# Local layers of a small transformer: two feed-forward banks, v and turned heads in the ps_turn banks, another order of work, and batches written out

## The chip, the cores and the metric

The kernel runs on one core of a Trainium2 chip. A core has five engines that each execute their own list of instructions in order and wait for one another through semaphores: PE (matrix products), DVE (vectors), ACT (activations), POOL (GpSimd) and SP, which here only issues DMA transfers. The metric is the time of the whole program in microseconds (us); the median of three runs before the change is 1653.35 us.

## The reference

The input x has 4 sequences of 1024 tokens with 128 features. `reference()` computes two residual parts, each scaled by a modulation that comes from a small condition vector:

```python
h = _layernorm(x) * (1 + ca) + sa
x = x + ga * attention(h)            # 16 heads of 8 features, full softmax over 1024 keys
h = _layernorm(x) * (1 + cb) + sb
x = x + gb * local_layers(h)         # 2 layers
```

One local layer works on its own copy of x (`shift_token` takes the upper 64 features from the token before):

```python
h = shift_token(x)
q, k, v = split(h @ wqkv)                     # 8 heads of 64 features
q, k = rotary(l2norm(q) * qs, l2norm(k) * ksc)
o = softmax(8 * q @ k.T, over own window of 64 and the one before, causal) @ v
x = x + o @ wo
h = layernorm(shift_token(x)) * lg + lb       # over 128 features
a, g = split(h @ w1 + b1)                     # 341 features each
x = x + (a * gelu(g)) @ w2 + b2
```

Everything is in float32, apart from bfloat16 parts in the first attention.

## The kernel before, in words

The program has four phases, one after the other. `prep_phase` turns x, takes the layer norm and projects q, k, v. `attention_phase` does the full attention: for each of 4 batches and 4 groups of 4 heads, PE multiplies q and k twice, once so that DVE can take row maxima (L610) and once for ACT's exponentials (L582), and then the values (L686). `finish_attention_phase` divides, projects and normalises. `transformer_phase` does the two local layers.

In `attention_phase` each engine has its own function `batch(b)`. The first and the last batch are written out; the batches between run in a hardware loop (`Fori`) on SP, ACT and PE (batches 1 and 2), and on POOL and DVE the loop covers batches 0 to 2. In a loop, waits compare with register values.

`transformer_phase` has 64 tiles (two layers of 32 tiles of 128 tokens) and 16 chunks (of 512 tokens, four tiles). The order is written by hand: a list of slots s, and in each slot every engine runs a fixed list of steps, each for the tile s - offset or, once in four slots, for the chunk whose offset fits. `tile(s, 2)` is the tile that entered two slots ago; `chunk(s, 8)` gives a chunk only in every fourth slot. An engine executes its list strictly in order, so a step that waits holds all behind it.

A tile's way: `project_v` and `project_qk` (PE), `square_qk` (ACT), `sum_norms` (DVE), `invert_norms` (ACT), `unit_qk` (DVE: a Newton step, then q and k scaled to unit length), `rope` (POOL: four operations per tile), `turn_qk` (PE transposes), `keep_qk` (ACT copies k and q, L1265 and L1266), `similarity` (PE, masks first), `shift_sims` (DVE), `exponentials` (ACT), `turn_probs` (PE), `keep_probs` (ACT), `weigh_values` (PE), `divide_heads` (DVE), `turn_heads` (PE), `keep_heads` (ACT). SP sends each tile's v to the neighbour's half of v_mix.

A chunk's way, once its four tiles are through: `project_out` (PE), `add_out` (DVE), `centre` (PE), `square_mid` (ACT), `keep_centred` (DVE copy, L1441), `variance` (PE), `root_mid` (ACT: Ln, then Exp), `norm_mid` (DVE: a Newton step for the inverse root and the product, four operations, L1447 to L1456), `scale_mid` (ACT, L1301), three `gate` products (PE) each copied by `keep_gate` (ACT, L1309), `gelu` (ACT, with a table load before and one after, L1315 to L1317), three `linear` products (PE), each followed by `gated_hidden` (DVE, L1462), `project_down` (PE), `add_down` (DVE). `shift` (DVE, two copies, L1371) writes the shifted input of the next chunk.

PSUM has eight banks of 512 floats. q and k have two (ps_qk), the transposes of q/k and of the probabilities share two (ps_turn), the similarities and the weighed values share two (ps_sim), v and the turned heads share one (ps_vo), and all products of a chunk share one (ps_mid), so each of them waits until the one before has been read.

## Time and profile before

| | before |
|---|---|
| runs, median (lowest to highest) | 1653.35 us (1653.08 to 1655.29) |
| the profiled execution, its own time | 1655.98 us |
| its span | 1654.1 us |
| PE busy | 1431.1 us (87%) |
| DVE busy | 1278.8 us (77%) |
| ACT busy | 1122.8 us (68%) |
| POOL busy | 569.4 us (34%) |

The span runs from the first to the last instruction on the engines; the profiled execution's own time is 1.88 us longer. A busy share is an average over phases with different limits, so the sections below are read by stage. The attention lies from about 75 to 749 us, the local layers from about 802 us to the end. A row of the order of time says when an instruction (or a row of like ones) started, how long it took, and in brackets how long its engine had been idle before and which instruction released it.

### The profile page before, as it was taken

What the parts mean: (1) busy time and instruction counts of PE and PEld (TensorE: products, weight loads), DVE (VectorE), ACT (ScalarE), POOL (GpSimd) and SP (SyncE); (2) the same over time, 40 slices, a digit from 0 to 9 for tenths busy, and PEclk for the clock granted to TensorE, in tenths of its full rate; (3) what the DMA queues carried; (4) which work ended last, traced back from release to release, by engine and by line L of the source; (5) the groups of instructions that cost most, each with busy time, mean ns of one, the idle gap of its engine ahead of it and who ended that gap; (6) DMA issues with size and microseconds to landing.
All of it is one profiled execution on the core that took longest, in us unless ns stands there. A gap on an engine that the chain in (4) does not pass through costs nothing. (4 is left out here: it accounts for less than half of the span.)

```text
span 1654.1 us, 30523 instructions
## 1 busy us (share of the span) xinstructions
PE 1431.1 (87%) x10974; PEld 604.1 (37%) x10974; DVE 1278.8 (77%) x1505; ACT 1122.8 (68%) x1957; POOL 569.4 (34%) x476
## 2 busy tenths in 40 slices
PE   6679999999899999985677998888898888899875
PEld 3212222222122222211244555555555555555542
DVE  4579999999899999934478777777877777877843
ACT  3518888888788888885455666665566665566643
POOL 3303000000000000001376665656656656556510
PEclk9859999999999999997799999999999999999996
DMA  3951111111111110004011010100100100101001
GB/s 102 283 178 33 33 34 34 33 34 33 35 34 33 34 33 14 15 20 108 13 31 23 21 27 21 27 21 21 27 21 21 27 21 20 27 21 27 21 7 45
DMA packets 47772, 66.70 MB, mean 40 GB/s; under 512 B 9828, under 2 KB 21262, under 8 KB 47502
## 3 DMA queue, kind: packets, MB, share of 16 engines
q1 hardware_dynamic: 47629, 64.78, 14.5%
q8 instruction: 92, 1.51, 0.4%
q14 instruction: 51, 0.41, 0.1%
HBM read 24.26 MB, written 23.07 MB: 29 GB/s over the span
## 5 line engine op out<-in xcount | busy, mean ns | idle before, releaser
L610 DVE TENSOR_REDUCE row_max<-ps_max 128x1 f32<-128x1024 f32 x512 | 603.3, 1220 | 37.8 <-PE ps_max L645 33.7
L582 ACT ACTIVATE probs<-ps_score 128x512 f32<-128x512 f32 x1024 | 528.7, 604 | 89.3 <-PE ps_score L672 89.1
L645 PE MATMUL ps_max<-k_stack,q_stack 48*128 48x512 bf16 x1024 | 351.7, 399 | 11.5 <-PEq L84 7.0
L672 PE MATMUL ps_score<-q_stack,k_stack 51*128 51x512 bf16 x1024 | 310.3, 386 | 35.7 <-ACT probs L582 24.6
L686 PE MATMUL ps_out<-probs,v_slots 128*16 128x512 f32 x2048 | 273.6, 601 | 0.0
L1531 POOL TENSOR_TENSOR turned<-unit,table 128x1024 f32<-128x1024 f32 x64 | 156.5, 2445 | 301.1 <-DVE unit L1396 301.1
L672 PEld LDWEIGHTS ps_score<-q_stack,k_stack 51*128 51x128 bf16 x1024 | 76.3, 94 | 364.0 <-ACT probs L582 320.1
L506 POOL TENSOR_TENSOR max_parts<-zeros,row_max 128x16 bf16<-128x16 f32 x32 | 7.3, 230 | 581.6 <-DVE row_max L610 581.6
L1535 POOL TENSOR_TENSOR turn_sin<-unit,table 128x512 f32<-128x512 f32 x128 | 175.0, 1388 | 0.0
L1539 POOL TENSOR_TENSOR turned<-turned,turn_sin 128x1024 f32<-128x1024 f32 x64 | 151.8, 2371 | 5.0
L1276 ACT ACTIVATE probs_t<-ps_turn 128x1024 f32<-128x1024 f32 x64 | 65.6, 1025 | 102.9 <-PE ps_turn L1112 102.7
L1073 PE MATMUL ps_qk<-wqkv,shifted 128*128 128x512 f32 x256 | 127.5, 621 | 4.2 <-DVE unit L1396 4.2
L1462 DVE SCALAR_TENSOR_TENSOR hidden<-ps_mid,b,hidden 128x512 f32<-128x512 f32 (+1 forms) x48 | 35.8, 747 | 102.5 <-ACT hidden L1316 72.6
L645 PEld LDWEIGHTS ps_max<-k_stack,q_stack 48*128 48x128 bf16 x1024 | 75.0, 94 | 107.6 <-DVE row_max L610 97.8
L1249 ACT ACTIVATE f_squares<-ps_qk 128x1024 f32<-128x1024 f32 x64 | 65.3, 1021 | 68.9 <-PE ps_qk L1073 68.9
L1271 ACT ACTIVATE f_probs<-f_probs 128x1024 f32<-128x1024 f32 x64 | 67.8, 1060 | 65.2 <-DVE f_probs L1409 65.2
L1126 PE MATMUL ps_sim<-v_mix,probs_t 128*64 128x65 f32 x1024 | 72.7, 224 | 28.7 <-DVE f_probs L1409 26.9
L1376 DVE TENSOR_REDUCE norms<-f_squares 128x16 f32<-128x1024 f32 x64 | 77.6, 1213 | 20.7 <-ACT f_squares L1249 20.7
L1112 PE MATMUL ps_turn<-identity,f_probs 128*128 128x128 f32 x512 | 67.3, 274 | 26.0 <-ACT q_t L1266 26.0
L1405 DVE TENSOR_REDUCE top<-ps_sim 128x8 f32<-128x1024 f32 x64 | 77.9, 1217 | 10.4 <-PE ps_sim L1100 10.0
L1168 PE MATMUL ps_mid<-mid_h,w 128*128 128x512 f32 (+1 forms) x96 | 56.3, 669 | 34.0 <-ACT mid_h L1301 25.3
L1112 PEld LDWEIGHTS ps_turn<-identity,f_probs 128*128 128x128 f32 x512 | 57.3, 141 | 68.4 <-issue 68.4
(159 smaller groups left out, 2186.7 us busy)
## 6 DMA issues: line engine op xcount, KB each, us to landing
v_mix<-v_aug SPq DMA_DIRECT2D x128, 130.0 KB, 2.3
...
q_stack<-max_rows SPq DMA_DIRECT2D x128, 3.0 KB
...
```

Of the source, the lines that this page charges most:

```text
L582: nc.scalar.activation(probs[:, n % RING, h], ps_score[slot % BANKS][:, :], ACT.Exp, scale=ATT_SCALE).then_inc(bank_read, 1)
L610: nc.vector.tensor_reduce(row_max[:, c, q, h:h + 1], ps_max[k % 2][:, :, :].rearrange("p a k -> p (a k)"), AX.X, ALU.max).then_inc(max_tak ...
L645: mm = nc.tensor.matmul(ps_max[k % 2][:, half, :], t["q_stack"][rows, 2 * j + pair, q * P:(q + 1) * P], t["k_stack"][rows, 2 * j + pair, h ...
L672: nc.tensor.matmul(ps_score[slot % BANKS][:, :], t["k_stack"][rows, 2 * j + pair, k * P:(k + 1) * P], t["q_stack"][rows, 2 * j + pair, c * ...
L686: mm = nc.tensor.matmul(ps_out[32 * h:32 * h + VW, :], t["v_slots"][:, j, k, h, :], probs[:, n % RING, h], start=(k == 0), stop=(k == KT - 1))
L1073: mm = nc.tensor.matmul(ps_qk[:, w * INNER:(w + 1) * INNER], own_rows(n), wqkv[:, n // LAYER, w * INNER:(w + 1) * INNER], start=True, stop ...
L1112: mm = nc.tensor.transpose(ps_turn[:, h * P:(h + 1) * P], probs[:, n % 2, h, :], t["identity"][:, :])
L1376: nc.vector.tensor_reduce(norms[:, n % 2, :], squares[:, :].rearrange("p (h d) -> p h d", d=LD), AX.X, ALU.add).then_inc(normed_in, 1)
L1405: nc.vector.tensor_reduce(top[:, n % 2, :].rearrange("p (h a) -> p h a", a=2), sims, AX.X, ALU.max).then_inc(top_ready, 1)
L1531: nc.gpsimd.tensor_tensor(a_out, x, cos.broadcast_to((P, 2, LH, LD)), ALU.mult).then_inc(rope_step, 1)
L1535: nc.gpsimd.tensor_tensor(b_out[:, :, :, d:d + LD // 2], x[:, :, :, e:e + LD // 2], sin[:, :, :, d:d + LD // 2].broadcast_to((P, 2, LH, LD ...
L1539: nc.gpsimd.tensor_tensor(turned[:, n % 2, :], turned[:, n % 2, :], turn_sin[:, :], ALU.add).then_inc(rotated, 1)
```

## The change

In `attention_phase` the five `Fori` loops become Python loops, so that all four batches are written out. The hunk for SP stands for all five.

In `transformer_phase` ps_vo and ps_mid go. The two banks become ps_a and ps_b, both for the chunk's products; v goes to the second bank of ps_turn, the turned heads to its first. `shift` moves from DVE to SP and becomes two DMA transfers of 64 partitions; its semaphore becomes two, by parity. The Newton step is rewritten: ACT makes half the squared guess (`mid_half`, a third operation in `root_mid`), DVE's first step multiplies the variance by it in PSUM in place, the second and third make the product with the centred values read from ps_b. The sign that this leaves is undone by `minus_g`, the negated gain. `keep_centred` goes. The waits on PE change with the banks, and the lists of steps of PE, ACT and DVE get another order; POOL's stays.

```diff
@@ -482,7 +483,7 @@
                         fill_stack(sp, t, b + 1, j)
 
             batch(0, first=True)
-            with sp.Fori(1, B - 1) as b:
+            for b in range(1, B - 1):
...
-        mid_c = sb("mid_c", [P, CH])
+        mid_n = sb("mid_n", [P, CH])
+        minus_g = sb("minus_g", [P, DEPTH])
         mid_sq = sb("mid_sq", [P, CH])
+        mid_half = sb("mid_half", [P, CH])
         mid_h = sb("mid_h", [P, CH])
...
-        ps_vo = ctx.enter_context(nc.psum_tensor("ps_vo", [P, INNER], F32))
-        ps_mid = ctx.enter_context(nc.psum_tensor("ps_mid", [P, CH], F32))
+        ps_a = ctx.enter_context(nc.psum_tensor("ps_a", [P, CH], F32))
+        ps_b = ctx.enter_context(nc.psum_tensor("ps_b", [P, CH], F32))
+        ps_o, ps_v = ps_turn[:, 0:INNER], ps_turn[:, INNER:]
+        ps_gate, ps_linear = (ps_a, ps_b, ps_a), (ps_b, ps_a, ps_b)
...
+            def shift(c):
+                l, b, par, at = place(c)
+                src = layer_buffers(l)[0]
+                if l:
+                    sp.wait_ge(x_out, c - (NCH - 1))
+                after(sp, qk_done, TPC * (c - 1))
+                for lo in (0, 64):
+                    first = par * CH + (lo == 0)
+                    sp.dma_start(shifted[lo:lo + 64, c % 2, :], src[lo:lo + 64, b, first:first + CH]
+                                 ).then_inc(shift_ready[c % 2], 16)
+
+            shift(0)
             for n in range(TILES):
+                if n % TPC == 1 and n // TPC + 1 < CHUNKS:
+                    shift(n // TPC + 1)
...
-                    pe.wait_ge(shift_ready, n // TPC + 1)
-                after(pe, v_kept, n)
-                after(pe, heads_kept, n - 4)
-                nc.tensor.matmul(ps_vo[:, :], own_rows(n), wqkv[:, n // LAYER, 2 * INNER:], start=True, stop=True
+                    c = n // TPC
+                    pe.wait_ge(shift_ready[c % 2], 32 * (c // 2 + 1))
+                after(pe, turn_kept, n - 1)
+                if n == 1:
+                    pe.wait_ge(v_kept, 1)
+                nc.tensor.matmul(ps_v, own_rows(n), wqkv[:, n // LAYER, 2 * INNER:], start=True, stop=True
...
+                after(pe, heads_kept, n - 2)
+                if n < 3:
+                    after(pe, turn_kept, n)
+                    pe.wait_ge(v_kept, n + 2)
...
+                pe.wait_ge(v_kept, min(n + 4, TILES))
                 if n + 1 >= TILES:
+                    pe.wait_ge(heads_kept, n - 1)
...
-                pe.wait_ge(v_kept, min(n + 5, TILES))
-                if n + 4 >= TILES:
+                pe.wait_ge(probs_kept, min(n + 2, TILES))
+                if n + 1 >= TILES:
...
             def centre(c):
                 pe.wait_ge(mid_ready, c + 1)
-                nc.tensor.matmul(ps_mid[:, :], t["center"][:, :], x_mid[:, c % 2, 0:CH], start=True, stop=True
+                after(pe, hidden_ready, 3 * c)
+                nc.tensor.matmul(ps_b[:, :], t["center"][:, :], x_mid[:, c % 2, 0:CH], start=True, stop=True
                                  ).then_inc(mid_centred, 1)
 
             def variance(c):
                 pe.wait_ge(mid_squared, c + 1)
-                pe.wait_ge(mid_c_kept, c + 1)
-                nc.tensor.matmul(ps_mid[:, :], t["mean"][:, :], mid_sq[:, :], start=True, stop=True
+                nc.tensor.matmul(ps_a[:, :], t["mean"][:, :], mid_sq[:, :], start=True, stop=True
                                  ).then_inc(mid_var, 1)
 
             def gate(c, k):
                 at, width = HCH[k]
-                if k == 0:
+                if k < 2:
                     pe.wait_ge(mid_h_ready, c + 1)
                 else:
-                    pe.wait_ge(gate_kept, 3 * c + k)
-                nc.tensor.matmul(ps_mid[0:width, :], w1[:, place(c)[0], HID + at:HID + at + width], mid_h[:, :],
+                    pe.wait_ge(gate_kept, 3 * c + 1)
+                nc.tensor.matmul(ps_gate[k][0:width, :], w1[:, place(c)[0], HID + at:HID + at + width], mid_h[:, :],
                                  start=True, stop=True).then_inc(gate_done, 1)
 
             def linear(c, k):
                 at, width = HCH[k]
-                if k == 0:
-                    pe.wait_ge(gate_kept, 3 * c + 3)
+                if k < 2:
+                    pe.wait_ge(gate_kept, 3 * c + 2 + k)
                 else:
-                    pe.wait_ge(hidden_ready, 3 * c + k)
-                nc.tensor.matmul(ps_mid[0:width, :], w1[:, place(c)[0], at:at + width], mid_h[:, :],
+                    pe.wait_ge(hidden_ready, 3 * c + 1)
+                nc.tensor.matmul(ps_linear[k][0:width, :], w1[:, place(c)[0], at:at + width], mid_h[:, :],
...
             for s in SLOTS:
+                if tile(s, 2) is not None:
+                    turn_qk(tile(s, 2))
+                if chunk(s, 8) is not None:
+                    project_out(chunk(s, 8))
+                if chunk(s, 9) is not None:
+                    variance(chunk(s, 9))
+                if chunk(s, 10) is not None:
+                    gate(chunk(s, 10), 2)
+                if chunk(s, 11) is not None:
+                    linear(chunk(s, 11), 1)
+                if tile(s, 0) is not None:
+                    project_v(tile(s, 0))
+                if tile(s, 2) is not None:
+                    similarity(tile(s, 2))
                 if tile(s, 3) is not None:
                     turn_probs(tile(s, 3))
-                if chunk(s, 10) is not None:
-                    linear(chunk(s, 10), 0)
-                if tile(s, 2) is not None:
-                    similarity(tile(s, 2))
-                if chunk(s, 8) is not None:
-                    centre(chunk(s, 8))
                 if chunk(s, 11) is not None:
                     linear(chunk(s, 11), 2)
                 if tile(s, 0) is not None:
                     project_qk(tile(s, 0))
+                if chunk(s, 9) is not None:
+                    gate(chunk(s, 9), 0)
+                if chunk(s, 8) is not None:
+                    centre(chunk(s, 8))
                 if chunk(s, 11) is not None:
                     project_down(chunk(s, 11))
                 if chunk(s, 10) is not None:
-                    linear(chunk(s, 10), 1)
-                if chunk(s, 8) is not None:
-                    variance(chunk(s, 8))
-                if chunk(s, 9) is not None:
-                    gate(chunk(s, 9), 0)
+                    linear(chunk(s, 10), 0)
                 if tile(s, 4) is not None:
                     turn_heads(tile(s, 4))
                 if tile(s, 3) is not None:
                     weigh_values(tile(s, 3))
                 if chunk(s, 9) is not None:
                     gate(chunk(s, 9), 1)
-                if tile(s, 1) is not None:
-                    turn_qk(tile(s, 1))
-                if chunk(s, 9) is not None:
-                    gate(chunk(s, 9), 2)
-                if tile(s, -1) is not None:
-                    project_v(tile(s, -1))
-                if chunk(s, 7) is not None:
-                    project_out(chunk(s, 7))
...
                 act.wait_ge(mid_logged, c + 1)
                 nc.scalar.activation(mid_sq[:, :], mid_sq[:, :], ACT.Exp, scale=-0.5).then_inc(mid_rstd_ready, 1)
+                act.wait_ge(mid_rstd_ready, c + 1)
+                nc.scalar.activation(mid_half[:, :], mid_sq[:, :], ACT.Square, scale=ROOT_HALF).then_inc(mid_half_ready, 1)
...
-                nc.scalar.activation(mid_h[:, :], mid_c[:, :], ACT.Identity, scale=ln_g[:, l:l + 1],
+                nc.scalar.activation(mid_h[:, :], mid_n[:, :], ACT.Identity, scale=minus_g[:, l:l + 1],
...
             for s in SLOTS:
                 if tile(s, 3) is not None:
                     keep_probs(tile(s, 3))
                 if tile(s, 0) is not None:
-                    keep_v(tile(s, 0))
+                    square_qk(tile(s, 0))
+                if chunk(s, 9) is not None:
+                    keep_gate(chunk(s, 9), 0)
                 if chunk(s, 8) is not None:
                     square_mid(chunk(s, 8))
-                if chunk(s, 9) is not None:
-                    scale_mid(chunk(s, 9))
-                if tile(s, 0) is not None:
-                    square_qk(tile(s, 0))
+                if tile(s, 4) is not None:
+                    keep_heads(tile(s, 4))
                 if tile(s, 2) is not None:
                     exponentials(tile(s, 2))
                 if chunk(s, 9) is not None:
-                    keep_gate(chunk(s, 9), 0)
-                if tile(s, 4) is not None:
-                    keep_heads(tile(s, 4))
+                    keep_gate(chunk(s, 9), 1)
                 if tile(s, 0) is not None:
                     invert_norms(tile(s, 0))
-                if chunk(s, 9) is not None:
-                    keep_gate(chunk(s, 9), 1)
+                if tile(s, 1) is not None:
+                    keep_qk(tile(s, 1))
                 if chunk(s, 8) is not None:
                     root_mid(chunk(s, 8))
-                if tile(s, 1) is not None:
-                    keep_qk(tile(s, 1))
+                if tile(s, -1) is not None:
+                    keep_v(tile(s, -1))
                 if chunk(s, 9) is not None:
                     keep_gate(chunk(s, 9), 2)
                     gelu(chunk(s, 9))
+                if chunk(s, 8) is not None:
+                    scale_mid(chunk(s, 8))
...
-            def shift(c):
-                l, b, par, at = place(c)
-                src = layer_buffers(l)[0]
-                if l:
-                    dve.wait_ge(x_out, c - (NCH - 1))
-                after(dve, qk_done, TPC * (c - 1))
-                for lo in (0, 64):
-                    first = par * CH + (lo == 0)
-                    op = nc.vector.tensor_copy(shifted[lo:lo + 64, c % 2, :], src[lo:lo + 64, b, first:first + CH])
-                op.then_inc(shift_ready, 1)
...
-            def keep_centred(c):
-                dve.wait_ge(mid_centred, c + 1)
-
-                dve.wait_ge(mid_squared, c + 1)
+            def norm_mid(c):
+                dve.wait_ge(mid_half_ready, c + 1)
+                nc.vector.scalar_tensor_tensor(out=ps_a[:, :], in0=ps_a[:, :], scalar=EPS, in1=mid_half[:, :],
+                                               op0=ALU.add, op1=ALU.mult).then_inc(mid_step, 1)
+                dve.wait_ge(mid_step, 2 * c + 1)
                 after(dve, mid_h_ready, c)
-                nc.vector.tensor_copy(mid_c[:, :], ps_mid[:, :]).then_inc(mid_c_kept, 1)
-
-            def norm_mid(c):
-                dve.wait_ge(mid_rstd_ready, c + 1)
-
-                after(dve, linear_done, 3 * c)
-                nc.vector.scalar_tensor_tensor(out=mid_h[:, :], in0=mid_sq[:, :], scalar=-0.5, in1=mid_sq[:, :],
-                                               op0=ALU.mult, op1=ALU.mult).then_inc(mid_step, 1)
-                dve.wait_ge(mid_step, 3 * c + 1)
-                nc.vector.scalar_tensor_tensor(out=mid_h[:, :], in0=ps_mid[:, :], scalar=EPS, in1=mid_h[:, :],
-                                               op0=ALU.add, op1=ALU.mult).then_inc(mid_step, 1)
-                dve.wait_ge(mid_step, 3 * c + 2)
-                nc.vector.scalar_tensor_tensor(out=mid_sq[:, :], in0=mid_h[:, :], scalar=1.5, in1=mid_sq[:, :],
-                                               op0=ALU.add, op1=ALU.mult).then_inc(mid_step, 1)
-                dve.wait_ge(mid_step, 3 * c + 3)
-                nc.vector.tensor_tensor(mid_c[:, :], mid_c[:, :], mid_sq[:, :], ALU.mult).then_inc(mid_normed, 1)
+                nc.vector.scalar_tensor_tensor(out=mid_n[:, :], in0=ps_a[:, :], scalar=1.5, in1=mid_sq[:, :],
+                                               op0=ALU.subtract, op1=ALU.mult).then_inc(mid_step, 1)
+                dve.wait_ge(mid_step, 2 * c + 2)
+                nc.vector.tensor_tensor(mid_n[:, :], ps_b[:, :], mid_n[:, :], ALU.mult).then_inc(mid_normed, 1)
...
             for s in SLOTS:
+                if tile(s, 4) is not None:
+                    divide_heads(tile(s, 4))
+                if tile(s, 1) is not None:
+                    unit_qk(tile(s, 1))
                 if chunk(s, 11) is not None:
+                    gated_hidden(chunk(s, 11), 1)
                     gated_hidden(chunk(s, 11), 2)
-                if chunk(s, -1) is not None:
-                    shift(chunk(s, -1))
                 if chunk(s, 9) is not None:
                     norm_mid(chunk(s, 9))
+                if chunk(s, 8) is not None:
+                    add_out(chunk(s, 8))
+                if tile(s, 2) is not None:
+                    shift_sims(tile(s, 2))
                 if chunk(s, 10) is not None:
                     gated_hidden(chunk(s, 10), 0)
-                if chunk(s, 8) is not None:
-                    keep_centred(chunk(s, 8))
-                if tile(s, 2) is not None:
-                    shift_sims(tile(s, 2))
                 if tile(s, 0) is not None:
                     sum_norms(tile(s, 0))
                 if chunk(s, 11) is not None:
                     add_down(chunk(s, 11))
-                if tile(s, 3) is not None:
-                    divide_heads(tile(s, 3))
-                if tile(s, 0) is not None:
-                    unit_qk(tile(s, 0))
-                if chunk(s, 10) is not None:
-                    gated_hidden(chunk(s, 10), 1)
-                if chunk(s, 7) is not None:
-                    add_out(chunk(s, 7))
```

Left out are the declarations of semaphores, the renaming of banks in the steps that only read or write another bank (`project_out`, `project_down`, `square_mid`, `add_out`, `add_down`, `gated_hidden`, `keep_v`, `keep_heads`, `keep_gate`), and the one line that negates the gain.

## Rows read from the trace of the kernel before

**Rows 1.** Order of time, DVE, attention: start us, us, engine, line, operation, count.

```profile
149.12 11.87 DVE L610 TENSOR_REDUCE row_max<-ps_max 128x1 f32<-128x1024 f32 x10 [0.38 <-PE ps_max L645]
...
266.68 11.88 DVE L610 TENSOR_REDUCE row_max<-ps_max 128x1 f32<-128x1024 f32 x10 [0.38 <-PE ps_max L645]
...
605.41 11.88 DVE L610 TENSOR_REDUCE row_max<-ps_max 128x1 f32<-128x1024 f32 x10 [0.38 <-PE ps_max L645]
```

**Rows 2.** Order of time, PE, where the attention loop's second pass begins.

```profile
432.01 0.38 PE L672 MATMUL ps_score<-q_stack,k_stack 51*128 51x512 bf16 x1 [3.23 <-issue]
```

**Rows 3.** Order of time, POOL, local layers: first rope step of three tiles.

```profile
814.45 2.34 POOL L1531 TENSOR_TENSOR turned<-unit,table 128x1024 f32<-128x1024 f32 x1 [22.88 <-DVE unit L1396]
...
884.44 2.34 POOL L1531 TENSOR_TENSOR turned<-unit,table 128x1024 f32<-128x1024 f32 x1 [2.70 <-DVE unit L1396]
...
1571.00 2.36 POOL L1531 TENSOR_TENSOR turned<-unit,table 128x1024 f32<-128x1024 f32 x1 [4.26 <-DVE unit L1396]
```

**Rows 4.** Busy us by stage: length, PE, PEld, DVE, ACT, POOL, granted clock, DMA share, GB/s.

```profile
947.28:1143.41 196.13, 175.41 (x1624) 104.07 (x1624) 151.12 (x219) 122.11 (x189) 120.80 (x64) 1.00 0.10 23
...
1614.00:1654.10 40.10, 23.63 (x46) 9.36 (x46) 11.94 (x17) 12.63 (x18) 0.00 (x0) 0.64 0.17 47
```

**Rows 5.** Order of time, PE, one slot of the local layers.

```profile
1124.46 0.60 PE L1138 MATMUL ps_vo<-identity,heads 128*128 128x128 f32 x4
1125.88 0.24 PE L1126 MATMUL ps_sim<-v_mix,probs_t 128*64 128x65 f32 x1 [0.82 <-DVE f_probs L1409]
...
1126.97 1.09 PE L1081 MATMUL ps_turn<-identity,turned 128*128 128x128 f32 x8
1127.90 1.02 PE L1067 MATMUL ps_vo<-wqkv,shifted 128*128 128x512 f32 x2
1128.76 3.60 PE L1147 MATMUL ps_mid<-heads_t,wout 128*128 128x512 f32 x8
1132.19 1.04 PE L1112 MATMUL ps_turn<-identity,f_probs 128*128 128x128 f32 x8
1133.16 0.41 PE L1093 MATMUL ps_sim<-masks,identity_bf 64*64 64x512 bf16 x4
...
1134.37 1.12 PE L1153 MATMUL ps_mid<-x_mid,center 128*128 128x512 f32 x2
1135.34 1.88 PE L1073 MATMUL ps_qk<-wqkv,shifted 128*128 128x512 f32 x4
1137.06 1.10 PE L1159 MATMUL ps_mid<-mid_sq,mean 128*128 128x512 f32 x2
```

**Rows 6.** Order of time, ACT, then PE: gelu, copies of q/k, scaling; the waiting transposes.

```profile
1106.49 0.68 ACT L1309 ACTIVATE hidden<-ps_mid,b 85x512 f32<-85x512 f32 x1
...
1111.37 1.02 ACT L1276 ACTIVATE probs_t<-ps_turn 128x1024 f32<-128x1024 f32 x1
...
1142.46 0.58 ACT L1265 ACTIVATE k_t<-ps_turn 128x512 f32<-128x512 f32 x1
1142.94 0.59 ACT L1266 ACTIVATE q_t<-ps_turn 128x512 f32<-128x512 f32 x1
...
1148.41 0.81 ACT L1301 ACTIVATE mid_h<-mid_c,ln_b,ln_g 128x512 f32<-128x512 f32 x1 [2.13 <-DVE mid_c L1456]
...
1143.67 1.06 PE L1112 MATMUL ps_turn<-identity,f_probs 128*128 128x128 f32 x8 [1.19 <-ACT q_t L1266]
```

**Rows 7.** Order of time, DVE: Newton steps beside POOL, and in the tail.

```profile
1143.97 0.69 DVE L1450 SCALAR_TENSOR_TENSOR mid_h<-ps_mid,mid_h 128x512 f32<-128x512 f32 x1
1144.69 2.01 DVE L1453 SCALAR_TENSOR_TENSOR mid_sq<-mid_h,mid_sq 128x512 f32<-128x512 f32 x1
...
1583.38 0.69 DVE L1453 SCALAR_TENSOR_TENSOR mid_sq<-mid_h,mid_sq 128x512 f32<-128x512 f32 x1
```

**Rows 8.** The page's DMA issues: count, KB each, median us to landing.

```profile
v_mix<-v_aug SPq DMA_DIRECT2D x128, 130.0 KB, 2.3
```

**Rows 9.** Chain of waits that ended last: start us, us, what.

```profile
1626.47 2.09 PE ps_mid L1168 x2
```

42 lines of the change are left out of this document (22 added, 20 removed).

## Prediction

> **What bounds the kernel now.** I read the busy shares by stage first, then the order of time on each engine inside one stage, then the waits. The stage views name two long stages. In attention, DVE is the bound: the maxima follow one another with gaps of a few tenths, and half a group takes 117.56/6 = 19.59 us before the hardware loop is entered [rows 1]. Inside the loop the seventeen halves from 266.68 to 605.41 take 338.73, which is 5.70 more than 17 x 19.59 [rows 1]. One place makes most of it: PE stands still for 3.23 us with the releaser "issue", that is with no semaphore to wait for, at the point where the loop's second pass begins [rows 2]. The local layers are the other stage. From the ninth tile on they repeat every four tiles (one chunk): rope starts on POOL at 884.44 and 1571.00 bound 56 tiles, 686.56 us, so 14 chunk periods of 49.04 each [rows 3]. In that stage PE is busy 175.41 of 196.13 us, DVE 151.12, ACT 122.11, POOL 120.80 [rows 4]: PE is nearest to its limit, but the limit is order, not work. I price each PE step from its start to the next step's start in a slot without a stall [rows 5]: turned heads 0.60 (its row's duration, since a stall follows), values 1.09, turned q/k 0.93, v projection 0.86, output projection 3.43 (0.43 a matmul), turned probabilities 0.97, similarity 1.21, centring 0.97 (I take this for each of the eight single projections of a chunk), q/k projection 1.72. Four tiles are 4 x 7.38 = 29.5, one chunk's extra is 3.43 + 8 x 0.97 + 6 x 0.43 = 13.8: 43.3. PE therefore loses 5.7 of every 49.04 us to waits, at the single feed-forward bank and at ps_turn. 43.3 is the floor for any order.
>
> **The written-out batches.** All five engines lose their branch. I expect the 3.23 us halt and the slower matmuls behind it to go, with the 0.07 us that each half in the loop is longer: -5.7 [rows 1, 2]. The part before the loop, which is already straight code, shows the 19.59. Bounds: 0 (the halt comes back at another place) and -5.7.
>
> **The new order, slot by slot.** A slot is one tile; with s its number, every slot has one kind of chunk work by s mod 4. Times run from the slot's first instruction on PE (turned q/k of tile s-2). A copy on ACT that follows a matmul starts about 0.04 after its end, and PE starts 0.14 after an ACT copy ends: q_t ends at 1143.53, the transposes that waited begin at 1143.67 [rows 6]. In the new order v goes into the second bank of ps_turn, so its projection now waits for the copies of turned q/k: 1.09 for the transposes, two copies, 0.48 to the second's start and 0.59 [rows 6], so 2.36 at the earliest. Queued behind that wait on PE is the whole slot; only the chunk work placed ahead of it covers it.
>
> Slot 0 (output projection): 0.93 + 3.43 cover the copies entirely. 0.93 + 3.43 + 0.86 + 1.21 + 0.97 + 1.72 + 0.97 + 0.60 + 1.09 = 11.78, no stall; add_out on DVE (two passes like the PSUM step of rows 7, 0.69 each) ends at 6, before the centring at 9.1 asks for it.
>
> Slot 1 (variance, gates 0 and 1): v projection 2.36 to 3.22, similarity to 4.43. ACT is in root_mid: Ln, Exp and the added square, three passes over 128x512 at 0.69 (the gate copy's 0.68 [rows 6]), 2.11 to 4.18; only then keep_v, to 4.70, for which the turned probabilities wait: 4.84. Then 0.97 + 1.72 + gate 0.97 = 8.50. Beside it DVE does three Newton steps, 4.22 to 6.38, and ACT scales (0.81 [rows 6]) to 7.22 and copies the probabilities to 8.17, so the turned heads could go at 8.31; 0.19 of slack. Shift_sims, queued behind the Newton steps on DVE, ends at 8.8, before the values at 9.10. 8.50 + 0.60 + 1.09 + 0.97 = 11.16.
>
> Slot 2 (gate 2, linear 0): v projection at 2.55 (the copies stand behind invert_norms), keep_v to 4.19. The third gate copy to the end of the gelu and its two table loads is 1111.37 - 1106.49 = 4.88 [rows 6], so keep_probs runs 8.97 to 9.99 and the turned heads, which share ps_turn now, begin at 10.13. PE had finished linear 0 at 8.3: a stall of 1.8, the largest. 10.13 + 0.60 + 1.09 = 11.82.
>
> Slot 3 (linear 1 and 2, down): v at 2.43, similarity to 4.50, probabilities 5.47, linear 2 6.44, q/k 8.16, down (6 x 0.43) 10.74, heads and values 12.43.
>
> Sum 11.78 + 11.16 + 11.82 + 12.43 = 47.19 against 49.04: -1.85 a chunk, 14 chunks, -25.9. POOL does not stop it: rope now starts about 3 us into the next slot and takes 120.80/16 = 7.55 [rows 4], its result is asked for at that slot's end (11.2 to 12.4), with 0.6 to 1.8 us to spare. The first eight tiles have no chunk work. They run at 69.99/7 = 10.0 a slot [rows 3] because each tile must go round q/k, square, norms, rope, turn, copies; that loop gains the v projection (0.86) and loses the turned probabilities from it: 0.
>
> **Newton, copies and shift on DVE.** The third of the four old Newton steps reads only SBUF: it takes 2.01 us while POOL turns a tile, and 0.69 in the tail after POOL has finished. The second, with an input in PSUM, takes 0.69 beside the same POOL work [rows 7]. All three new steps have one PSUM input. I take 0.69 each; the first also writes PSUM, which no arithmetic row of DVE shows: bounds 0.69 and 2.01. [...] The shift copies become two transfers on SP. They are issued about three slots (over 30 us) before their use and land in some 2.3 us, as the v_mix transfers of the same size do [rows 8]; behind their waits on SP stand only v_mix transfers, used three slots later, and the waits (x_out of seven chunks ago, q/k of the chunk before last) are long past. So nothing in the steady state; DVE's saved time is already inside the walk. The first chunk's transfer is on the path: +1.0 (0 to 2.3). ACT gains one square a chunk, counted in slot 1.
>
> **The tail.** After the last rope nothing covers chunk 15's chain, and PE runs at half clock (0.64 granted over the last 40 us [rows 4], 2.09 for a gate [rows 9]). Two banks let gates 1 and 2 start without the copy before each (0.68 and two hand-overs, 0.75, twice) and linear 1 run under the gelu (as a gate, 2.09), and the centred copy (0.69 and its hand-over, 0.8) falls out: -4.4. Chunk 14 has the same links at full clock: about -2.6. Together -7.0; bounds 0 and -9.
>
> **Sum.** -5.7 - 25.9 + 1.0 - 7.0 = -37.6. The profiled execution took 1655.98 (span 1654.10 and 1.88 around it): 1618.4. It lay 2.63 above the median of 1653.35, so the median should come to 1615.7, say 1616.
>
> **Rivals.** (a) Less is lost than I think: ACT reaches the gelu sooner, and the 1.8 in slot 2 and the 0.4 in slot 1 close by three quarters. For it: ACT is only 62% busy. Against: its order is fixed, and the gelu stands ahead of keep_probs. Period 45.5, 24 less: 1592. (b) The four-tenant bank: q/k, v, probabilities and heads pass through ps_turn one after another, eight hand-overs between PE and ACT in a slot. ACT executes in order, and a copy that comes late for any other reason moves all that follows; 0.35 more in each slot gives 48.6: 1616 + 14 x 1.4 = 1636. For it: in slots 1 to 3 the copies leave PE no cover beyond 0.97. Against: every such wait is in the walk. (c) Slower: the Newton chain in slot 1. If the three steps cost 2.01 each (the first because it writes PSUM, the others because POOL turns a tile at that moment), scaling, keep_probs and turned heads come 3.96 - 0.19 = 3.8 later, period 51.0, +27 for 14 chunks, less 11.7 elsewhere: 1669. It decides from (37.6/14 + 0.19)/3 = 0.96 more a step, 1.65 each. For it: the 2.01 row. Against: the 0.69 row with PSUM input in the same moment. (d) The order does nothing: PE's waits only move, period 49.04, the halt goes, the tail is eaten by clock: 1653.35 - 5.7 + 1.0 = 1649.
>
> **How the numbers follow.** Forecast (1602 to 1630) 0.61, (a) 0.14, (b) 0.17, (c) 0.04, (d) 0.04. A difference under 0.2%, 3.3 us, can't be told from none. (d) lies at that border; I split it. Faster 0.93, same 0.03, slower 0.04. The range for 8 in 10: from 1592, (a), to 1640, past (b).
>
> **What would show it.** Rope starts 47.2 apart by chunk, with slots of about 11.8, 11.2, 11.8 and 12.4; PE's longest wait in the stage at the turned heads behind keep_probs in the gelu slot, 1.8 us; the v projection waiting for q_t by 0.4 to 0.7 in three of four slots and not in the fourth; three DVE steps of 0.69 each; halves of 19.59 through all attention and no halt at 428. A Newton step over 1.6, a POOL without idle time before its first step, or a period of 49 would make the prediction wrong.

## The result: 1615.7 us, and where the time went

The changed kernel takes 1615.7 us (median of 4 runs, 1613.6 to 1616.3) against 1653.9 for the kernel before in the same comparison: a ratio of 0.977, 95% interval 0.975 to 0.978. The profiled execution took 1616.27, its span is 1614.5. Rope on POOL again marks the stages. Of the changed kernel, POOL, order of time (start us, duration, operation; in brackets the idle time before it and what ended it), tiles 0, 7 and 63:

```profile
809.62 2.34 POOL L1534 TENSOR_TENSOR turned<-unit,table 128x1024 f32<-128x1024 f32 x1 [24.03 <-DVE unit L1414]
...
886.02 2.34 POOL L1534 TENSOR_TENSOR turned<-unit,table 128x1024 f32<-128x1024 f32 x1 [2.70 <-DVE unit L1414]
...
1536.82 2.35 POOL L1534 TENSOR_TENSOR turned<-unit,table 128x1024 f32<-128x1024 f32 x1 [4.70 <-DVE unit L1414]
```

Laid against [rows 3], the 39.6 us by which the span fell split into four stretches:

| stretch | before | after | change | predicted |
|---|---|---|---|---|
| start to rope 0 (preparation, attention, first transfer) | 814.45 | 809.62 | -4.8 | -5.7 + 1.0 |
| rope 0 to rope 7 (tiles without chunk work) | 69.99 | 76.40 | **+6.4** | 0 |
| rope 7 to rope 63 (14 periods) | 14 x 49.04 | 14 x 46.49 | **-35.8** | -25.9 (47.19 a period) |
| rope 63 to the end | 83.1 | 77.7 | -5.4 | -7.0 |

The sum agrees better than its terms, and that is luck: the steady stage gave 9.9 more than forecast, the first tiles took 6.4 back and the tail gave 1.6 less. The first row's agreement is in part luck too: the first full half of the maxima starts at 129.26 here and at 126.57 in e1_loops (both shown below), with the same code up to there.

In the steady stage the slots run much as the walk said. Of the changed kernel, PE, order of time, in four slots of chunk work:

```profile
1305.88 1.02 PE L1088 MATMUL ps_turn<-wqkv,shifted 128*128 128x512 f32 x2
1306.84 0.41 PE L1118 MATMUL ps_sim<-masks,identity_bf 64*64 64x512 bf16 x4
...
1320.54 1.02 PE L1195 MATMUL ps_a<-mid_h,w 128*128 128x512 f32 x2
1321.40 0.60 PE L1165 MATMUL ps_turn<-identity,heads 128*128 128x128 f32 x4
...
1326.40 1.12 PE L1088 MATMUL ps_turn<-wqkv,shifted 128*128 128x512 f32 x2 [0.46 <-ACT q_t L1293]
...
1331.32 1.02 PE L1204 MATMUL ps_b<-mid_h,w 128*128 128x512 f32 x2
1334.10 0.63 PE L1165 MATMUL ps_turn<-identity,heads 128*128 128x128 f32 x4 [1.76 <-ACT probs_t L1303]
...
1338.01 1.12 PE L1088 MATMUL ps_turn<-wqkv,shifted 128*128 128x512 f32 x2 [0.32 <-ACT q_t L1293]
1339.07 0.41 PE L1118 MATMUL ps_sim<-masks,identity_bf 64*64 64x512 bf16 x4
...
1341.21 1.02 PE L1204 MATMUL ps_b<-mid_h,w 128*85 128x512 f32 x2
1342.07 1.88 PE L1094 MATMUL ps_qk<-wqkv,shifted 128*128 128x512 f32 x4
```

The longest stall, turned heads behind keep_probs in the gelu slot, is 1.76 (forecast 1.8). But a single projection with no wait behind it steps on after 0.86 (1320.54 to 1321.40, 1341.21 to 1342.07), not the 0.97 that I took for all eight from the centring of [rows 5]; and the v projection, 0.86 in the walk, steps on after 0.96 to 1.06. The waits of PE in four periods, before and after (total us, times, longest):

```profile
PE ps_sim L1126 <- DVE f_probs L1409: 6.7, 8, 0.9
PE ps_turn L1112 <- ACT q_t L1266: 6.4, 8, 1.2
PE ps_mid L1168 <- ACT mid_h L1301: 5.6, 4, 1.4
PE ps_mid L1168 <- ACT hidden L1309: 1.7, 4, 0.4
```
```profile
PE ps_turn L1165 <- ACT probs_t L1303: 7.0, 4, 1.8
PE ps_turn L1088 <- ACT q_t L1293: 4.4, 12, 0.5
```

20.4/4 = 5.1 a period has become 11.4/4 = 2.85, which is 2.25 of the 2.55 gained. The Newton steps are short, all three, the first with its result in PSUM too ([rows 7] had 2.01 for one). Of the changed kernel, DVE:

```profile
1317.32 0.70 DVE L1456 SCALAR_TENSOR_TENSOR ps_a<-ps_a,mid_half 128x512 f32<-128x512 f32 x1 [1.15 <-ACT mid_half L1324]
1318.05 0.69 DVE L1460 SCALAR_TENSOR_TENSOR mid_n<-ps_a,mid_sq 128x512 f32<-128x512 f32 x1
1318.78 0.69 DVE L1463 TENSOR_TENSOR mid_n<-ps_b,mid_n 128x512 f32<-128x512 f32 x1
```

In attention, halves start 19.60 apart from 129.26 to 697.66 (29 halves, 568.40), where [rows 1] had 19.93 on average in its loop; the halt of [rows 2] is gone:

```profile
129.26 11.87 DVE L611 TENSOR_REDUCE row_max<-ps_max 128x1 f32<-128x1024 f32 x10 [0.39 <-PE ps_max L646]
...
148.86 11.88 DVE L611 TENSOR_REDUCE row_max<-ps_max 128x1 f32<-128x1024 f32 x10 [0.39 <-PE ps_max L646]
...
697.66 11.88 DVE L611 TENSOR_REDUCE row_max<-ps_max 128x1 f32<-128x1024 f32 x10 [0.39 <-PE ps_max L646]
```

The step that failed shows in the windows of five slots of the first tiles, before and then after (length, busy us of each engine with instructions, granted clock, DMA share, GB/s):

```profile
824.50:874.50 50.00, 37.53 (x430) 23.97 (x429) 37.49 (x52) 26.39 (x43) 36.20 (x21) 0.98 0.12 28
```
```profile
819.40:876.10 56.70, 44.99 (x428) 28.22 (x432) 31.52 (x48) 26.52 (x44) 35.85 (x21) 0.83 0.13 29
```

The same work takes 6.7 longer, at a granted clock of 0.83. PE's busy time is longer, not its work: the v projection, now first in line behind the turned q/k, waits for their copies (1.2 to 2.8 a slot), and in slots at the low clock the similarity's matmuls take 1.92 (from 822.45, 0.50 granted over 819 to 824) where the full clock gives 1.04 (from 853.55, 1.00 over 848 to 855). Two of the six waits, of the changed kernel:

```profile
830.57 1.21 PE L1088 MATMUL ps_turn<-wqkv,shifted 128*128 128x512 f32 x2 [2.80 <-ACT q_t L1293]
...
852.26 1.13 PE L1088 MATMUL ps_turn<-wqkv,shifted 128*128 128x512 f32 x2 [1.22 <-ACT q_t L1293]
```

### The profile page after: what moved, and what is told of

It is laid out like the page before. It is cut to its first block, busy times and chain, and to the rows that moved or that the text cites. A ratio compares the mean times of both kernels' runs of the same rounds, so it can differ in the third digit from the quotient of the medians.

```text
span 1614.5 us, 28445 instructions
## 1 busy us (share of the span) xinstructions
PE 1427.6 (88%) x10974; PEld 604.5 (37%) x10974; DVE 1191.5 (74%) x1442; ACT 1130.5 (70%) x1973; POOL 547.7 (34%) x476
## 4 chain that ended last, share of the span: by engine, by line
PE 34%; ACT 8%; issue 4%; DVE 2%; POOL 2%; POOLq 0%; DMA 0%; SPq 0%; ACTq 0%; DVEq 0%
PE ps_qk L1094 5%; PE ps_turn L1088 4%; PE ps_a L1174 3%; PE ps_sim L1153 3%; PE ps_turn L1139 3%; PE ps_turn L1106 3%; PE ps_a L1210 3%; PE ps_sim L1125 2%; PE ps_turn L1165 2%; ACT q_t L1293 2%; ACT L1346 1%; ACT k_t L1292 1%; PE ps_b L1195 1%; PE ps_a L1195 1%; ACT probs_t L1303 1%
## 5 line engine op out<-in xcount | busy, mean ns | idle before, releaser
L1534 POOL TENSOR_TENSOR turned<-unit,table 128x1024 f32<-128x1024 f32 x64 | 151.0, 2359 | 294.3 <-DVE unit L1414 294.3
L1538 POOL TENSOR_TENSOR turn_sin<-unit,table 128x512 f32<-128x512 f32 x128 | 159.9, 1271 | 0.0
L1094 PE MATMUL ps_qk<-wqkv,shifted 128*128 128x512 f32 x256 | 124.1, 608 | 4.2 <-DVE unit L1414 4.2
L1270 ACT ACTIVATE v_aug<-ps_turn 128x512 f32<-128x512 f32 x64 | 38.0, 593 | 93.2 <-PE ps_turn L1088 93.2
L1088 PE MATMUL ps_turn<-wqkv,shifted 128*128 128x512 f32 x128 | 74.0, 661 | 30.8 <-ACT q_t L1293 24.5
L1414 DVE TENSOR_TENSOR unit<-ps_qk,inv_norm 128x1024 f32<-128x1024 f32 x64 | 78.3, 1224 | 2.6 <-DVE inv_norm L1409 0.5
L1427 DVE TENSOR_TENSOR f_probs<-ps_sim,top 128x1024 f32<-128x1024 f32 x64 | 78.3, 1224 | 2.2
L1106 PE MATMUL ps_turn<-identity,turned 128*128 128x128 f32 x512 | 70.0, 280 | 8.6 <-POOL turned L1542 8.4
L1155 PE MATMUL ps_sim<-v_aug,probs_t 128*64 128x65 f32 x1024 | 74.8, 226 | 0.0
```

Source lines behind the costliest of these rows:

```text
L1088: nc.tensor.matmul(ps_v, own_rows(n), wqkv[:, n // LAYER, 2 * INNER:], start=True, stop=True).then_inc(v_done, 1)
L1094: mm = nc.tensor.matmul(ps_qk[:, w * INNER:(w + 1) * INNER], own_rows(n), wqkv[:, n // LAYER, w * INNER:(w + 1) * INNER], start=True, stop ...
L1106: mm = nc.tensor.transpose(ps_turn[:, k * P:(k + 1) * P], turned[:, n % 2, k * P:(k + 1) * P], t["identity"][:, :])
L1534: nc.gpsimd.tensor_tensor(a_out, x, cos.broadcast_to((P, 2, LH, LD)), ALU.mult).then_inc(rope_step, 1)
L1538: nc.gpsimd.tensor_tensor(b_out[:, :, :, d:d + LD // 2], x[:, :, :, e:e + LD // 2], sin[:, :, :, d:d + LD // 2].broadcast_to((P, 2, LH, LD ...
```

## The experiments

My theory: the order of the instructions on PE, with what each waits for, sets the period; the edits count by what they do to that walk. Rivals: DVE relieved of work; the second feed-forward bank; the written-out loops; and, for the first tiles, the clock against the order. Each run is compared with the kernel before in runs beside it; a period is rope 7 to rope 63 over 14.

| run | median us | ratio to before (95%) | period | rope 0 to 7 | rope 63 to end |
|---|---|---|---|---|---|
| after | 1615.7 | 0.977 (0.975 to 0.978) | 46.49 | 76.4 | 77.7 |
| e1_loops | 1646.6 | 0.995 (0.994 to 0.997) | 49.02 | 70.0 | 83.1 |
| e2_sbuf_step | 1618.5 | 0.978 (0.977 to 0.980) | 46.91 | 76.5 | 77.2 |
| e3_shift_dve | 1612.6 | 0.975 (0.973 to 0.977) | 46.49 | 76.0 | 76.1 |
| e4_fill | 1610.6 | 0.973 (0.972 to 0.975) | 46.48 | 71.0 | 76.9 |
| e5_one_bank | 1619.7 | 0.980 (0.979 to 0.982) | 46.50 | 76.4 | 82.8 |
| e6_probs_early | 1610.4 | 0.975 (0.973 to 0.976) | 46.36 | 76.9 | 73.4 |
| e7_qk_early | 1619.3 | 0.980 (0.978 to 0.982) | 46.47 | 81.5 | 74.2 |
| e8_old_banks | 1594.6 | 0.965 (0.963 to 0.966) | 44.98 | 69.7 | 82.7 |
| e9_tail_bank | 1588.2 | 0.960 (0.959 to 0.962) | 45.00 | 69.8 | 79.2 |
| e10_newton | 1633.7 | 0.989 (0.987 to 0.991) | 47.69 | 70.0 | 80.0 |
| e11_old_newton | 1635.5 | 0.989 (0.987 to 0.991) | 48.36 | 69.9 | 83.0 |

### e1_loops: the written-out batches alone

```diff
-            with pe.Fori(1, B - 1) as b:
+            for b in range(1, B - 1):
                 batch(b)
```
(and so on the other four engines, in the kernel before)

> The kernel before with nothing changed but the five batch loops of attention written out. If the 3.23 us halt and the 0.07 us a half are all that attention gives: 5.7 us less than before, 1648 (ratio 0.9966), halves of 19.59 throughout, and the local layers still at 49.0 a chunk. If attention hid more (instruction loading at other places), 1640 or less; if the halt only moves to another place, no change, 1653.

1646.6, a ratio of 0.995: about 8 less, with an interval (5 to 11) that holds 5.7. The period is untouched at 49.02. DVE's maxima in this run:

```profile
126.57 11.88 DVE L610 TENSOR_REDUCE row_max<-ps_max 128x1 f32<-128x1024 f32 x10 [0.39 <-PE ps_max L645]
...
694.88 11.88 DVE L610 TENSOR_REDUCE row_max<-ps_max 128x1 f32<-128x1024 f32 x10 [0.39 <-PE ps_max L645]
```

Halves start 19.60 apart throughout (29 halves, 568.31), so the 23 halves for which [rows 1] has 456.29 (149.12 to 605.41) take 450.7 here: 5.6 less. So the loops are worth what the halt and the slower halves showed, and the rest of the gain is the local layers'.

### e2_sbuf_step: one Newton step from SBUF alone

```diff
-                nc.vector.scalar_tensor_tensor(out=ps_a[:, :], in0=ps_a[:, :], scalar=EPS, in1=mid_half[:, :],
+                nc.vector.scalar_tensor_tensor(out=mid_n[:, :], in0=ps_a[:, :], scalar=EPS, in1=mid_half[:, :],
...
-                nc.vector.scalar_tensor_tensor(out=mid_n[:, :], in0=ps_a[:, :], scalar=1.5, in1=mid_sq[:, :],
+                nc.vector.scalar_tensor_tensor(out=mid_n[:, :], in0=mid_n[:, :], scalar=1.5, in1=mid_sq[:, :],
```

> The kernel after, but the first Newton step writes SBUF and so the second reads SBUF alone while POOL turns a tile. If the order on PE sets the period: the step goes from 0.69 to about 2.0, scaling, keep_probs and turned heads come some 1.3 later with 0.2 to 0.3 of slack, period 46.5 + 1.0 = 47.5, so +14 to +17: 1631. If DVE has room to spare (72% busy in that stage) and the chain behind it doesn't matter: 1616. [...]

DVE's three steps, and POOL beside them:

```profile
1319.94 0.69 DVE L1457 SCALAR_TENSOR_TENSOR mid_n<-ps_a,mid_half 128x512 f32<-128x512 f32 x1 [1.15 <-ACT mid_half L1324]
1320.67 1.12 DVE L1460 SCALAR_TENSOR_TENSOR mid_n<-mid_n,mid_sq 128x512 f32<-128x512 f32 x1
```
```profile
1318.87 2.37 POOL L1534 TENSOR_TENSOR turned<-unit,table 128x1024 f32<-128x1024 f32 x1 [4.50 <-DVE unit L1414]
1321.20 2.94 POOL L1538 TENSOR_TENSOR turn_sin<-unit,table 128x512 f32<-128x512 f32 x2
```

The step takes 1.12 rather than 2.0: it begins late in a POOL instruction, and ends 0.55 after that one does (1321.79 against 1321.24); the fourteen such steps beside POOL end 0.54 to 0.56 after it. So my size was wrong, but the period rose by 0.42 for 0.43 more on DVE: the Newton chain has no slack to speak of. That DVE is busy only 70% of the time (131.29 of 188.00 us, 942 to 1130) does not help it.

### e3_shift_dve: the shift back on DVE

```diff
-                    sp.dma_start(shifted[lo:lo + 64, c % 2, :], src[lo:lo + 64, b, first:first + CH]
-                                 ).then_inc(shift_ready[c % 2], 16)
+                    nc.vector.tensor_copy(shifted[lo:lo + 64, c % 2, :], src[lo:lo + 64, b, first:first + CH]
+                                          ).then_inc(shift_ready[c % 2], 16)
```
(called on DVE ahead of the second gated product of slot 3)

> The kernel after, with the shift back on DVE as two copies for each chunk in place of the two transfers on SP. If the order on PE sets the period: the copies (1.1 to 1.5 each beside POOL) fall into slot 3, where DVE stands idle 2.7 us ahead of the third gated product, and cost at most some tenths a chunk; the first transfer (2.3) falls away: 1613 to 1620. If what made the kernel faster was DVE being relieved: 2.2 to 2.9 a chunk, 16 chunks, +35 to +46: 1651 or more.

The period is the same, 46.49, though DVE copies for 2.92 in every chunk but the first; rope 0 starts at 807.30 instead of 809.62. PE's first v projection, here and in the kernel after:

```profile
797.84 2.05 PE L1074 MATMUL ps_turn<-wqkv,shifted 128*128 128x512 f32 x2 [5.00 <-DVE shifted L1386]
```
```profile
799.34 2.04 PE L1088 MATMUL ps_turn<-wqkv,shifted 128*128 128x512 f32 x2 [6.29 <-DMA shifted<-xa]
```

The transfers gave nothing in the steady state and cost 1.3 once, at the start: 6.29 of waiting instead of 5.00 (predicted +1.0). That the whole 2.3 at rope 0 is theirs is not shown: e8, with the transfers, has rope 0 at 807.10. Taking work off DVE is not in itself what helped.

### e4_fill: more matmuls in the first eight slots

```diff
+            def fill(count):
+                for _ in range(count):
+                    nc.tensor.matmul(ps_a[:, :], t["center"][:, :], wqkv[:, 0, 0:INNER], start=True, stop=True)
...
+                if 0 <= s < 8:
+                    fill(2)
```
(behind turn_qk)

> The kernel after, with two more matmuls of 128x512 on PE (their result in the free bank is never read) in each of the first eight slots, between the turned q/k and the v projection, where PE stands idle 1.2 to 2.8 us. If the half clock of these slots is what made them 6.4 us longer than before: they fall from 76.4 to about 70, and the whole to 1609 to 1611, with the granted clock of the stretch near 1. If it is the order alone (the copies of q/k behind the inverted norms on ACT): 76 and 1616 or, where the added matmuls outlast the wait, up to 1622.

Rope 0 to rope 7 falls to 70.96, and the clock from rope 1 to rope 7 is 1.00 (length, busy us of each engine, granted clock, DMA share, GB/s):

```profile
819.10:880.28 61.18, 53.85 (x545) 33.24 (x544) 37.71 (x58) 32.56 (x53) 43.02 (x24) 1.00 0.14 32
```

Only work that nobody reads was added, to the very wait. So 5.4 of the 6.4 us are the half clock; the wait itself lies, at full clock, beside the loop that set 10.0 a slot before.

### e7_qk_early: useful work in the same wait

```diff
+                if 0 <= s < 8:
+                    project_qk(s)
                 if chunk(s, 8) is not None:
                     project_out(chunk(s, 8))
```
(and in these slots square_qk ahead of keep_probs on ACT, the projection's later place left out, and the waits that this needs)

> The kernel after, with the q/k projection of the first eight slots put right behind the turned q/k (and its square ahead of keep_probs), so that PE works in its wait for the copies of q/k. If the half clock follows from that wait: rope 0 to rope 7 fall from 76.4 to 70 or, the loop being shorter, to 66; in all 1605 to 1610. If the clock stays low in spite of the work, or the rope on POOL then sets the pace: 73 to 76, 1613 to 1617.

Both theories missed: 81.5, longer than the 76.4 without the edit. The projection, issued early, waits itself:

```profile
846.48 1.96 PE L1097 MATMUL ps_qk<-wqkv,shifted 128*128 128x512 f32 x4 [2.08 <-DVE unit L1421]
```

Its bank is free only when DVE has normalised the previous tile. v projection and similarity now stand behind that wait, the maxima behind the similarity, and the sums of squares, which the next normalising needs, behind the maxima on DVE. The loop grew to 10.9 (846.48 to 857.33), and longer where the clock was low (0.66 in 829 to 839).

### e5_one_bank: the gates, linears and down projection in one bank

```diff
-        ps_gate, ps_linear = (ps_a, ps_b, ps_a), (ps_b, ps_a, ps_b)
+        ps_gate, ps_linear = (ps_a,) * 3, (ps_a,) * 3
```
(with the waits that one bank needs)

> The kernel after, with the three gates, three linears and the down projection all in the first feed-forward bank again; only the centring keeps the second. If it is the order that counts, the copies that the one bank asks for are already done when their matmul comes (gate 2 alone comes 0.2 early): period 46.5 to 46.7, plus 3 to 5 in the tail, 1619 to 1624. If the second bank is what shortened the period, the waits of before at that bank come back (1.4 behind the scaled input, 0.4 behind a gate copy): +1.8 a chunk and the tail, 1645.

Period 46.50, no difference from two banks; rope 63 to the end 82.8, where the kernels with two banks have 73.4 to 77.7 (after, e2 to e4, e6, e7). The second bank is worth some 5 us (82.8 against 77.7), all of it in the tail, where nothing else covers the copy before each projection.

### e6_probs_early: keep_probs between the two gelus

```diff
                 nc.scalar.activation(hidden[:, 0:2, :], hidden[:, 0:2, :], ACT.Gelu).then_inc(gelu_ready, 1)
+                if tile(place_slot(c) + 1, 3) is not None:
+                    keep_probs(tile(place_slot(c) + 1, 3))
                 nc.scalar.activation(hidden[0:width, 2, :], hidden[0:width, 2, :], ACT.Gelu).then_inc(gelu_ready, 1)
```
(`place_slot(c)` is 4c + 9, so this is tile 4c + 7; and left out at its old place in that slot)

> The kernel after, with keep_probs of the gelu slot put between the two gelu instructions on ACT, so that the turned heads find their bank free 1.8 us sooner. Theory of the walk: the stall only moves. The square of q/k comes out at the same time as now, exponentials, inverted norms and the copies of q/k follow it, and the next v projection starts at 1338.2 against 1338.0: period 46.4 to 46.7, 1615 to 1619. Rival (a) of the prediction: the stall closes, 1.1 to 1.8 less a chunk, 1591 to 1600. If a copy between the gelus brings table loads of its own (1.28 each): slower, about 1640.

```profile
1330.24 0.61 PE L1165 MATMUL ps_turn<-identity,heads 128*128 128x128 f32 x4
...
1333.56 1.06 PE L1106 MATMUL ps_turn<-identity,turned 128*128 128x128 f32 x8 [1.63 <-ACT heads_t L1309]
```

The stall of 1.76 is gone from the turned heads and stands, as 1.63, at the next tenant of the same bank: turned q/k wait for the heads' copy, which ACT makes after the square. Rival (a) of the prediction falls: the period gains 0.13. The copy in between brought no table load: the 16 ahead of the gelus and the 16 behind, 1.28 each, are those of the kernel after. The total went down by 3 us by the ratios, 5 by the medians. In the profiled executions the 14 periods give 1.7 and the tail 4.3 (73.4 against 77.7). From rope 63 to the end PE's turned heads wait, in the kernel after and then in e6:

```profile
PE ps_turn L1165 <- ACT probs_t L1303: 4.7, 2, 4.4
```
```profile
PE ps_turn L1165 <- ACT probs_t L1303: 2.8, 2, 2.4
```

So 1.9 of the tail's 4.3 is the edit; PE's other waits there agree within 0.1. The rest goes with the clock: 0.84 granted over e6's tail against 0.82. In e7, whose tail has unchanged code and the same waits, it is 74.2 at 0.86. What raised the clock there stays open.

### e8_old_banks: the new order with the old banks

```diff
-        ps_b = ctx.enter_context(nc.psum_tensor("ps_b", [P, CH], F32))
-        ps_o, ps_v = ps_turn[:, 0:INNER], ps_turn[:, INNER:]
-        ps_gate, ps_linear = (ps_a, ps_b, ps_a), (ps_b, ps_a, ps_b)
+        ps_vo = ctx.enter_context(nc.psum_tensor("ps_vo", [P, INNER], F32))
+        ps_o, ps_v = ps_vo[:, :], ps_vo[:, :]
+        ps_b, ps_gate, ps_linear = ps_a, (ps_a,) * 3, (ps_a,) * 3
...
+                nc.vector.tensor_copy(mid_n[:, :], ps_a[:, :]).then_inc(mid_c_kept, 1)
```
(with the waits of the old banks; the second Newton step writes PSUM, so that the third still reads one PSUM input)

> The kernel after in its new order, but with the banks of before: one bank for all of the feed-forward part (with the centred copy on DVE and three Newton steps that each read PSUM), one of their own for v and turned heads. Walk of the order: the v projection no longer waits for the copies of q/k (0.31, 0.46 and 0.32 less), turned heads run under keep_probs (0.6 less): period 44.8 to 45.5, the tail some 4 longer, the first eight slots 3 to 6 shorter: 1590 to 1603. If the two banks and the shared ps_turn are what made the kernel faster, their waits come back: period 48 to 49, 1640 or more.

1594.6: faster than the changed kernel by some 20 us (20 by the ratios, 21 by the medians). Four periods' waits of PE (900 to 1080):

```profile
PE ps_sim L1147 <- ACT probs_t L1297: 4.9, 4, 1.2
PE ps_a L1189 <- ACT mid_h L1324: 1.3, 4, 0.3
```

The v projection waits for no copy, the turned heads for no keep_probs: 2.85 of waits a period become 1.55, and the period 44.98. The first eight tiles are back at 69.7. There PE waits as long as in the changed kernel, but ahead of the turned q/k, and the clock holds (two waits, then five slots: length, busy us of each engine, granted clock, DMA share, GB/s):

```profile
834.09 1.09 PE L1102 MATMUL ps_turn<-identity,turned 128*128 128x128 f32 x8 [2.52 <-POOL turned L1543]
...
854.22 1.09 PE L1102 MATMUL ps_turn<-identity,turned 128*128 128x128 f32 x8 [2.13 <-POOL turned L1543]
```
```profile
816.85:866.79 49.94, 36.77 (x436) 23.50 (x438) 35.45 (x48) 27.01 (x45) 35.81 (x20) 0.98 0.15 33
```

One wait of 2.1 to 2.5 in each of these slots goes with a granted clock of 0.98, so the length of the wait alone does not set the clock. Sharing ps_turn between four tenants was a cost, 1.5 a period and 6.7 at the start, for a second bank that pays only in the tail (e5).

### e10_newton and e11_old_newton: order and Newton steps apart

Both have the old banks. e10 is the kernel before with the three new steps and their square; e11 is e8 with the four old ones:

```diff
-                nc.vector.scalar_tensor_tensor(out=mid_h[:, :], in0=mid_sq[:, :], scalar=-0.5, in1=mid_sq[:, :],
-                                               op0=ALU.mult, op1=ALU.mult).then_inc(mid_step, 1)
...
+                nc.vector.scalar_tensor_tensor(out=ps_mid[:, :], in0=ps_mid[:, :], scalar=EPS, in1=mid_half[:, :],
+                                               op0=ALU.add, op1=ALU.mult).then_inc(mid_step, 1)
```

> The kernel before, with its own order, banks, loops and shift, and only the three new Newton steps (and the square that they need on ACT). They end 2.5 to 3 us sooner than the four old ones (5.1 from first to last). If relief of that chain is what shortened the period: the wait for the scaled input (1.4) and that behind the maxima (0.8) close, less 0.55 by which the square delays the copies of q/k: period 47.4 to 47.8, 1632 to 1637. If the order on PE sets the period whatever DVE does: 48.5 to 49.3, 1646 to 1657.

> The new order with the old banks, and the four old Newton steps as well, so that of the local layers only the order (and the transfers on SP) is new. If the order alone gives the gain: period 45.0 to 45.6, 1595 to 1603. If the new order holds only with the short chain (scaling stands ahead of keep_probs on ACT, so 2.3 us more there reach the turned heads and values): period 46.5 to 47.3, 1616 to 1627.

| period, old banks | four old steps | three new steps |
|---|---|---|
| old order | 49.04 (before) | 47.69 (e10) |
| new order | 48.36 (e11) | 44.98 (e8) |

e10 came out as expected of a relieved chain. e11 came out at neither of its two ranges: its 47.2 at full clock, below, is in the second, its mean of 48.36 above it. With the short steps in the old order PE waits longer for the copies of q/k instead (6.4 before), in four periods (900 to 1094):

```profile
PE ps_turn L1116 <- ACT q_t L1270: 9.0, 8, 1.9
```

Neither half does it alone. The short steps give 1.35 in the old order and 3.38 in the new; the order gives 0.68 with the long steps and 2.71 with the short. e11's two long steps, on SBUF alone, the POOL instruction in which the first begins, and PE's gate behind them in two neighbouring chunks:

```profile
1132.33 2.00 DVE L1461 SCALAR_TENSOR_TENSOR mid_sq<-mid_h,mid_sq 128x512 f32<-128x512 f32 x1
1134.36 1.62 DVE L1464 TENSOR_TENSOR mid_n<-mid_n,mid_sq 128x512 f32<-128x512 f32 x1
```
```profile
1130.89 2.89 POOL L1537 TENSOR_TENSOR turned<-unit,table 128x1024 f32<-128x1024 f32 x1 [4.41 <-DVE unit L1406]
```
```profile
1089.68 1.13 PE L1189 MATMUL ps_a<-mid_h,w 128*128 128x512 f32 x2 [2.62 <-ACT mid_h L1322]
...
1136.89 2.08 PE L1189 MATMUL ps_a<-mid_h,w 128*128 128x512 f32 x2 [2.62 <-ACT mid_h L1322]
```

PE waits 2.62 for the scaled input, 0.3 in e8: those 2.3 are what I had expected of the long chain. The rest of the 3.38 is the clock: after the same wait the gate runs at full clock in one chunk and at half in the next (2.08 for 1.13, granted 0.50 and 1.00 over these two rows). Five of the fourteen periods take 47.2, at a granted clock of 1.00, 2.3 above e8's 44.9; the other nine, at 0.93 to 0.96, take 48.4 to 51.3. Two neighbouring periods:

```profile
976.20:1023.40 47.20, 43.20 (x408) 26.07 (x407) 36.47 (x53) 30.36 (x47) 30.09 (x16) 1.00 0.13 30
1023.40:1072.03 48.63, 44.69 (x408) 26.84 (x407) 36.43 (x52) 30.57 (x47) 30.09 (x17) 0.96 0.13 28
```

Which of the moved steps makes the order's share was not taken apart.

### e9_tail_bank: what the runs point to

e8, with the second bank for the last chunk only, taken from ps_turn, which has no more tiles by then, and the first shift as two copies on DVE:

```diff
+        def ff_bank(c, i):
+            return ps_turn[:, 0:CH] if c == CHUNKS - 1 and i else ps_a
```

> The new order with the old banks (as the run before it), and two small things more: the last chunk alone takes its second feed-forward bank from ps_turn, which has no more tiles by then, and the first chunk's shift is two copies on DVE (the other fifteen stay transfers). If the second bank is worth something only where nothing covers the feed-forward chain: the tail falls from 82.7 to about 78 (as in the kernel after), and rope 0 starts some 2 sooner: 1594.6 - 4.5 - 2 = 1588 (1585 to 1591). If the tail's length came from the order or the clock instead: 1592 to 1595.

1588.2, the fastest of all, 27 below the changed kernel. The tail fell by 3.4 (82.7 to 79.2). Rope 0 did not start sooner in the profiled execution (807.76 against 807.10), though PE's first v projection waits 5.00 for the copies where it waits 6.37 in e8; so the copies' share of the total is not shown. The rest of the 6 us lies within what two comparisons differ by.

## Why the prediction was right, and where it was not

That the median met the forecast to 0.3 us is luck: its terms were wrong by 9.9 one way and by 6.4 and 1.6 the other.

**Loops.** Right: the maxima span 634.55 against 639.72 before, -5.2 for -5.7, and in e1, with the loops alone, the halves give 5.6. The 3.23 us "issue" halt goes with the branch: between 100 and 740 us PE has no wait with that releaser in the kernel after or in e1. No run shows what the halt itself was.

**The period.** The mechanism was right, its size too small by 0.70 a period: "Slot by slot", 47.19, measured 46.49, the slots 11.65, 10.88, 11.69 and 12.24 for 11.78, 11.16, 11.82 and 12.43. No one term makes the difference; step by step (0.73 in the period from 1301.52 to 1347.98) it is a sum of small ones. Three single projections, centring, gate 0 and linear 2, stepped on after 0.86 instead of 0.97: -0.33. Variance, gate 2, linear 0 and linear 1 stand ahead of a wait, where their price moves nothing, and gate 1 has 0.96. The copies on ACT for which PE waits came sooner: -0.33. Heads and values took 1.61 to 1.69 for 1.69, turned probabilities 0.90 to 0.93 for 0.97: -0.35. Against that the v projection, priced by the row between turned q/k and output projection, costs 0.96 ahead of the similarity and 1.06 behind a wait: +0.30. The stalls came out at the places walked: 0.31, 0.46, 0.32 and 1.76 for 0.46, 0.65, 0.53 and 1.8; the 0.41 ahead of slot 1's turned probabilities shrank to about 0.2.

**What the period's gain is made of.** I laid it to the order and counted the Newton steps as already inside. The runs give each a share, and the two need each other: with the long steps the new order's gate waits 2.62 (e11), with the short ones the old order waits for the copies of q/k (e10). Rival (c), Newton steps of 2.01, was the right danger, though all three steps took 0.69 to 0.70: e2 shows the price, 0.42 a period for 0.43 on DVE, where I had left 0.19 of slack. Rival (b), the four-tenant bank, was true as a cost, but already inside the walk: I had its stalls and did not ask what the period would be without the sharing.

**The first eight tiles: the step that failed.** "That loop gains the v projection (0.86) and loses the turned probabilities from it: 0." At full clock this holds (rope 876.06 to 886.02: 9.96). It failed since I walked the stretch at the clock of before and put nothing for the new wait between turned q/k and v projection. With that wait the clock fell to 0.83, which took 5.4 of the 6.4 us (e4); without the shared banks, and so without that wait, the stretch is 69.7 (e8). Why this wait costs the clock stays open: in e8 one as long, ahead of the turned q/k, goes with 0.98. The remaining 1.0 was not taken apart.

**Shift and tail.** The transfers are hidden, as said, and the first cost 1.3, not 1.0. The tail gave 5.4 of 7.0; by e5 the second bank's part, 5.1 between these two, is nearly all of it.
